# A graph network on one Trainium2 core: attention with pair signals and earlier logit sums, message passes with coarser signals

## The chip, the cores and the metric

One core of one Trainium2 chip. The metric is the device time of one launch in microseconds. The kernel is written by hand for the five engines: PE (TensorE), DVE (VectorE), ACT (ScalarE), POOL (GpSimd) and SP (SyncE), each with its own instruction stream, tied together by semaphores.

## The reference

A node table x (6250 x 256) and 100,000 edges sorted by destination go through four layers, each followed by a residual and a layer norm.

```python
# L0: two attention layers (H = 8 heads, C = 32), self loops added to the edges
alpha = a_i[dst] + a_j[src] + (edge and type terms)
alpha = where(alpha >= 0, alpha, 0.2 * alpha)
e = exp(alpha - segment_max(alpha, dst)[dst])
out = segment_sum(xs[src] * (e / segment_sum(e, dst)[dst]), dst) @ Wo + ...
# L1: convolution
m = (x @ W1)[src] * ((rbf @ Wr) * C[:, None]);  agg = segment_sum(m, dst)
# L2: relational
m = segment_sum(hW[edge_type, src], dst);  out = h @ sl_w.T + sl_b + m / maximum(deg, 1)
# L3: gated sums over dst -> src, weighted
```

## The kernel before, in words

**Tiling.** Edges lie in tiles of 128. Nodes lie in 50 tiles of 127 rows. A slot is a pair of an edge tile and a node tile that it touches; there are S = 832 slots in NG = 104 groups of GROUP = 8. Each gathered row tile x[b] holds one group; there are SETS = 4 of them. A product of a 128x128 one-hot (edge to local node) with the gathered rows gives a slot's sums, which DVE adds to the node tile's place in SBUF; the tile's number is a register that each engine loads from a table of slots (m.nrow).

**Attention** (phase_attention, L524 to L883, called for layers 1 and 2). Per group:
- POOL copies the group's source numbers to an index tile (L586) and issues eight indirect gathers of 264 columns (L590): features and the source's attention term. It may run four groups ahead, until the group's slot sums have been taken (o_ready, L585).
- SP loads the group's local destinations, broadcast over partitions (L605), and stores the first row of each slot's sums to a carry table (L615, L622).
- DVE builds the one-hot (onehot, L772) and its transpose (onehotT, L767). PE multiplies the transpose with the destinations' terms (dst_terms, L639); ACT picks the edge terms (pick_term, L707); DVE adds the three (logits_1, L781, and logits_2, L787), and logits_3 (L793) is the leaky function.
- For the segment maximum PE turns the logits and the flags "first edge of its node" (turn_logits, L648 and L649), DVE scans forward and back (scans, L800 to L806), PE turns the maxima back (turn_max, L655), DVE subtracts (shifts, L810 to L812), ACT takes exp (L713), and DVE multiplies the rows in four messages of two slots (L819).
- PE forms each slot's sums of AGG = 273 columns (slot_sums, L662), ACT copies them to SBUF (copy_sums, L720), DVE adds them (add, L828). Every slot has a signal of its own.

The order is written out by hand. PE's loop puts turn_logits, turn_max and dst_terms between the slot sums; DVE's period(g) mixes messages(g) with the adds of g - 1 and the logits, scans and shifts of g + 1. After 104 groups one more group is gathered, whose rows nothing sums.

```python
messages(g, b, 0); logits_1(g1, b1, t1); add_before(0); logits_2(g1, b1)
messages(g, b, 2); logits_3(g1, b1); add_before(1)
messages(g, b, 4); add_before(2); scans(g1, b1, 0); add_before(3); scans(g1, b1, 1); scans(g1, b1, 2)
messages(g, b, 6); add_before(4); shifts(g1, b1); add_before(5)
onehotT(g + 2, ...); add_before(6); add_before(7); onehot(g1, b1)
```

In layer 1 ACT also issues the zeroing of four tables in HBM (L693) ahead of its other work.

**Message passes** (phase_sum_messages, L1575 to L1754, run for "conv" and "rel"). POOL gathers (L1621), ACT makes the index tiles (L1693), DVE builds one-hots (L1715) from a counter row in PSUM, PE sums each slot (L1673), DVE adds from PSUM (L1735), one signal per slot and four PSUM banks. For conv, PE also forms filters (L1659), which DVE multiplies with the rows and the cutoff (L1724, L1726). For rel the rows have a column of ones, which counts a node's edges; phase_gate takes its maximum with 1 (L2140).

**The local destinations** are turned and stored once (phase_places, L886 to L917).

Of the kernel before, what the change touches and what calls it, by code (L numbers as in the profile page):

```python
# [524 lines left out]
def phase_attention(nc, m, d, l, sem):  # L525

# [3 lines left out]
    loc_ready = [sem(f"places_loaded{b}") for b in range(2)]  # L533
    terms_ready = sem("edge_terms_loaded")
    terms_picked = sem("slot_terms_picked")
    full_ready = sem("onehotT_ready")
    ai_ready = sem("dst_and_edge_terms")
    z_ready = sem("logit_sum")
    al_ready = sem("logits")
    pre_ready = sem("src_and_edge_terms")  # L540
# [9 lines left out]
    copied = sem("sums_copied")  # L550
    acc_done = sem("added")
    row_stored = [sem(f"carry_stored{b}") for b in range(2)]
    zeroed = sem("agg_zeroed")
    acc_zeroed = sem("tables_zeroed")
    BANKS = 4
    with ExitStack() as ctx:
# [3 lines left out]
        place = [sb(f"place{b}", [P, GROUP * P], BF16) for b in range(2)]  # L560
        terms = sb("terms", [P, TX * H])
# [3 lines left out]
        sums = [sb(f"sums{b}", [P, GROUP, AGG]) for b in range(2)]  # L565
        first = [sb(f"first{b}", [P, GROUP, H]) for b in range(2)]
# [3 lines left out]
        flag = sb("flag", [GROUP * H, P + 1])  # L570
        fwd = sb("fwd", [GROUP * H, P])
        mx = sb("mx", [GROUP * H, P])
        psA = ps("psA", [P, GROUP, H])
        psX = ps("psX", [GROUP * H, 2, P])
        psM = ps("psM", [P, GROUP, H])
        psO = [ps(f"psO{q}", [P, 512]) for q in range(BANKS)]
        NTURN = NG // SETS

        with nc.Block() as block:
            @block.gpsimd  # L580
            def _(pool):
                def gather(g, b, reused):
                    if reused:

                        pool.wait_ge(o_ready, (g - SETS + 1) * GROUP)  # L585
                    nc.gpsimd.tensor_copy(idx[b][:], m.src_slot[:, bass.ds(g * GROUP, GROUP)]).then_inc(idx_ready, 1)  # L586
# [10 lines left out]
                gather(NG, 0, True)  # L597
                pool.wait_ge(x_ready[0], 16 * GROUP * (NTURN + 1))

            @block.sync  # L600
            def _(sp):
# [4 lines left out]
                load_places(0, 0)  # L606
                load_places(1, 1)
                sp.dma_start(terms[:], d.terms[l - 1]).then_inc(terms_ready, 16)
                with sp.Fori(0, NG // 2 - 1) as it:
                    for b in range(2):  # L610
                        g = it * 2 + b
                        load_places(g + 2, b)

                        sp.wait_ge(copied, g * GROUP + GROUP + BANKS)
                        sp.dma_start(d.carry[bass.ds(g * GROUP, GROUP), :].rearrange("(o j) k -> o (j k)", o=1),  # L615
                                     sums[b][0:1, :, :].rearrange("o j k -> o (j k)")).then_inc(row_stored[b], 16)
                load_places(NG, 0)
                load_places(NG + 1, 1)
                for b in range(2):
                    g = NG - 2 + b  # L620
                    sp.wait_ge(copied, g * GROUP + GROUP + BANKS)
                    sp.dma_start(d.carry[g * GROUP:(g + 1) * GROUP, :].rearrange("(o j) k -> o (j k)", o=1),  # L622
                                 sums[b][0:1, :, :].rearrange("o j k -> o (j k)")).then_inc(row_stored[b], 16)
# [4 lines left out]
            def _(pe):  # L628
                regs = [pe.alloc_register(f"pe_n{l}_{j}") for j in range(GROUP)]
                pe.sem_inc(ai_ready, 1)  # L630

                def dst_terms(g, b):
                    pe.load(regs, m.nrow[0:1, bass.ds(g * GROUP, GROUP)])
                    ns = [pe.snap(r, min_val=0, max_val=NT - 1) for r in regs]

                    pe.wait_ge(z_ready, g + 1)
                    pe.wait_ge(full_ready, g + 3)
                    for j in range(GROUP):
                        ins = nc.tensor.matmul(psA[:, j, :], fullT[:, j, :], m.a_ij[:, bass.ds(ns[j] * (2 * H) + H, H)], start=True, stop=True)  # L639
                    ins.then_inc(ai_ready, 1)  # L640

                def turn_logits(g, b):

                    pe.wait_ge(al_ready, g + 2)
# [40 lines left out]
            def _(act):  # L685
# [17 lines left out]
                def pick_term(g, b, j, ts):  # L703
                    if j == 0:

                        act.wait_ge(pre_ready, g + 1)
# [1963 lines left out]
```

## Time and profile before

| | us |
|---|---|
| median of 3 runs | 8967.19 (8948.75 to 8969.27) |
| profiled execution, its time | 8918.31 |
| its span | 8916.6 |

| engine | busy us | share of the span |
|---|---|---|
| PE | 5961.4 | 67% |
| DVE | 4924.6 | 55% |
| ACT | 1820.4 | 20% |
| POOL | 4984.3 | 56% |

The mean granted TensorE clock is 0.733 of full speed. The span is the time from the first to the last instruction of the profiled execution. The busy shares are averages over stages; the windows by stage are read below. A line's group gives its busy time, the mean duration of one instruction in ns, and the idle time of its engine just before it with what ended it.

### The profile page before, as it was taken

The page shows a single profiled execution, that of the slowest core. Times are in us where ns is not written, and L with a number is a line of the kernel's source. Part 1 is how long each engine was busy: PE and PEld are TensorE (multiplying, and loading weights), DVE is VectorE, ACT ScalarE, POOL GpSimd, SP SyncE. Part 2 cuts the span into 40 slices and gives each one's busy share as a digit, 9 for nine tenths or more (in the row PEclk, how much of TensorE's full clock was granted, in tenths as well). Part 3 has the DMA queues.
Part 4 walks back from the last instruction along what each step waited for, and adds up shares of the span by engine and source line. Part 5 has one row for each costly group of instructions (what it writes and reads, how often), then busy time and mean ns, then how long its engine had stood idle before and what let it go on. Part 6 is the DMA issues. An engine that isn't in the chain of part 4 may idle for free. (4 is left out here: it accounts for less than half of the span.)

```text
span 8916.6 us, 114156 instructions
## 1 busy us (share of the span) xinstructions
PE 5961.4 (67%) x21566; PEld 4124.2 (46%) x21567; DVE 4924.6 (55%) x10802; ACT 1820.4 (20%) x6018; POOL 4984.3 (56%) x4428
## 2 busy tenths in 40 slices
PE   4547788757777777576777778955655566666650
PEld 2235555535555555356666634434444443333330
DVE  4247777767677777775444431144444644444438
ACT  0323333312333333121000011100000222222221
POOL 0057777720677777005777700057777288888870
PEclk7667767779777777765555559977777789889875
DMA  1473333322433333121111124433333366666665
GB/s 26 120 209 107 108 106 107 106 49 84 135 107 107 107 108 105 43 73 52 31 31 31 31 65 134 139 103 105 105 105 104 79 67 68 69 68 69 67 68 175
DMA packets 556640, 796.06 MB, mean 89 GB/s; under 512 B 97180, under 2 KB 430797, under 8 KB 555214
## 3 DMA queue, kind: packets, MB, share of 16 engines
q0 software_dynamic: 271168, 487.56, 27.0%
q1 hardware_dynamic: 258318, 280.98, 10.2%
q10 hardware_dynamic: 27092, 26.85, 1.1%
q8 instruction: 19, 0.31, 0.0%
q14 instruction: 43, 0.35, 0.0%
HBM read 543.23 MB, written 251.81 MB: 89 GB/s over the span
## 5 line engine op out<-in xcount | busy, mean ns | idle before, releaser
L590 POOL DMA_INDIRECT at_x<-table,at_idx x1680 | 1966.9, 1171 | 644.0 <-issue 459.4
L2217 POOL DMA_INDIRECT acc<-sc_rows,sc_idx x832 | 1356.6, 1631 | 298.4 <-DMA acc<-sc_rows,sc_idx 183.5
L1621 POOL DMA_INDIRECT rel_x<-rel_table,rel_idx x840 | 794.0, 945 | 966.0 <-DVE rel_x L1703 710.5
L662 PE MATMUL at_psO<-at_x,at_main 128*128 128x273 f32 x3328 | 1331.1, 550 | 0.0
L1621 POOL DMA_INDIRECT conv_x<-conv_table,conv_idx x840 | 805.6, 959 | 751.2 <-DVE conv_sums L1698 495.4
L720 ACT COPY at_sums<-at_psO 128x273 f32<-128x273 f32 x1664 | 642.1, 387 | 1738.0 <-PE at_psO L662 1675.5
L662 PEld LDWEIGHTS at_psO<-at_x,at_main 128*128 128x128 f32 x3328 | 807.5, 263 | 256.2 <-issue 62.8
L1673 PE MATMUL rel_psO<-rel_x,rel_hot 128*128 128x257 f32 x1664 | 612.7, 547 | 456.7 <-DMA rel_x<-rel_table,rel_idx 456.7
L2257 PE MATMUL sc_psR<-gated,sc_pick 128*128 x1664 | 591.7, 453 | 457.3 <-ACTq L2295 453.5
L828 DVE TENSOR_TENSOR agg<-agg,at_sums 128x273 f32 x1664 | 733.1, 441 | 49.2 <-DVE agg L828 4.0
L1673 PEld LDWEIGHTS rel_psO<-rel_x,rel_hot 128*128 128x128 f32 x1664 | 465.6, 287 | 604.3 <-issue 498.6
L2257 PEld LDWEIGHTS sc_psR<-gated,sc_pick 128*128 128x128 f32 x1664 | 298.5, 211 | 749.8 <-issue 741.2
L1735 DVE TENSOR_TENSOR rel_sums<-rel_sums,rel_psO 128x257 f32 x832 | 351.7, 423 | 492.2 <-PE rel_psO L1673 447.2
L1673 PE MATMUL conv_psO<-conv_msg,conv_hot 128*128 128x64 f32 x1664 | 409.4, 428 | 270.4 <-DVE conv_sums L1735 266.1
L819 DVE TENSOR_TENSOR at_x<-at_x 128x512 f32<-128x512 f32 x832 | 566.7, 681 | 0.3
L586 POOL COPY at_idx<-src_slot 128x8 int32 (+1 forms) x210 | 42.6, 203 | 935.6 <-POOLq L1378 445.2
L639 PE MATMUL at_psA<-a_ij,at_fullT 128*128 x3392 | 465.2, 273 | 116.5 <-DVE at_fullT L767 113.8
L639 PEld LDWEIGHTS at_psA<-a_ij,at_fullT 128*128 128x128 f32 x3392 | 449.1, 213 | 200.9 <-issue 200.9
L2293 ACT COPY sc_rows<-sc_psR 128x257 f32<-128x257 f32 x832 | 311.2, 374 | 1118.0 <-POOLq L2216 1098.6
L648 PE MATMUL at_psX<-ident,at_al 128*64 128x128 f32 x420 | 126.4, 397 | 597.9 <-DVE at_al L793 597.7
L1673 PEld LDWEIGHTS conv_psO<-conv_msg,conv_hot 128*128 128x128 f32 x1664 | 370.3, 327 | 309.5 <-DVE conv_sums L1735 304.8
L2360 DVE SCALAR_TENSOR_TENSOR sc_idxf<-sc_count,sc_delta 128x8 f32<-128x8 f32 x105 | 17.5, 167 | 713.0 <-POOLq L2216 712.6
(401 smaller groups left out, 9136.5 us busy)
## 6 DMA issues: line engine op xcount, KB each, us to landing
at_place<-places SPq DMA_DIRECT2D x212, 256.0 KB, 3.5
rel_table<-rt_rows SPq DMA_DIRECT2D x50, 1024.0 KB
at_x<-table,at_idx POOLq DMA_INDIRECT x1680
acc<-zeros ACTq DMA_DIRECT2D x4, 6553.5 KB, 59.4
la_t<-acc SPq DMA_DIRECT2D x40, 642.5 KB
conv_attr<-in_attr_T SPq DMA_DIRECT2D x840, 6.0 KB
conv_x<-conv_table,conv_idx POOLq DMA_INDIRECT x840, 2.4
rel_x<-rel_table,rel_idx POOLq DMA_INDIRECT x840, 2.7
```

The lines of the kernel that those rows point to most:

```text
L590: pool.indirect_dma_start(x[b][:, j, 0:TABW], None, d.table[0:NR, :], bass.IndirectOffsetOnAxis(ap=idx[b][:, j:j + 1], axis=0)).then_inc(x ...
L639: ins = nc.tensor.matmul(psA[:, j, :], fullT[:, j, :], m.a_ij[:, bass.ds(ns[j] * (2 * H) + H, H)], start=True, stop=True)
L662: nc.tensor.matmul(psO[j % BANKS][:, 0:AGG], main[b % 2][:, j, :], x[b][:, j, 0:AGG], start=True, stop=True).then_inc(o_ready, 1)
L720: nc.scalar.copy(sums[b % 2][:, j, :], psO[j % BANKS][:, 0:AGG]).then_inc(copied, 1)
L819: nc.vector.tensor_tensor(v, v, x[b][:, j:j + 2, D:D + H].unsqueeze(3).to_broadcast([P, 2, H, C]), ALU.mult).then_inc(rhs_ready, 1)
L828: nc.vector.tensor_tensor(to, to, sums[b % 2][:, j, :], ALU.add).then_inc(acc_done, 1)
L1621: pool.indirect_dma_start(x[b][:, j, 0:WIDE], None, table, bass.IndirectOffsetOnAxis(ap=idx[b][:, j:j + 1], axis=0)).then_inc(x_ready[b], 16)
L1673: nc.tensor.matmul(psO[j % BANKS][:, 0:K], hot[b % 2][:, j, :], rhs[:, j, :], start=True, stop=True).then_inc(o_ready, 1)
L1735: nc.vector.tensor_tensor(to, to, psO[j % BANKS][:, 0:K], ALU.add).then_inc(acc_done, 1)
L2217: pool.indirect_dma_start(d.acc[k][0:NR + P, :], bass.IndirectOffsetOnAxis(ap=idx[b][:, j:j + 1], axis=0), rows[b % 2][:, j, :], None, com ...
L2257: nc.tensor.matmul(psR[j % 4][:, 0:K], pick[b % 2][:, j, :], m.gated[:, bass.ds(ns[j] * K, K)], start=True, stop=True).then_inc(r_ready, 1)
L2293: nc.scalar.copy(rows[b % 2][:, j, :], psR[j % 4][:, 0:K]).then_inc(r_copied, 1)
```

## The change

In attention: POOL's index copy becomes a copy on ACT; the counter row for the one-hot is taken from PSUM; messages multiply with exps that ACT writes to PSUM (psE) beside those in the rows; DVE adds slot sums from PSUM, and ACT copies only their first row. PE sums edge, destination and source terms in PSUM (logit_sums) and ACT copies the result (copy_logits). Flags come from a new table in HBM that phase_places stores, for each of the eight heads. Slot sums signal once per two slots. PE runs two bf16 products of 128x512 on constant tiles four times a group (keep_busy). The 105th group is no longer gathered, in any of the passes; the last four groups are written out behind each loop. In the message passes o_ready comes once per 8 slots (conv) or 4 (rel), and the count of edges is a column of ones in the convolution's messages.

```diff
 phase_attention, POOL
-                        pool.wait_ge(o_ready, (g - SETS + 1) * GROUP)
-                    nc.gpsimd.tensor_copy(idx[b][:], m.src_slot[:, bass.ds(g * GROUP, GROUP)]).then_inc(idx_ready, 1)
+                        pool.wait_ge(o_ready, (g - SETS + 1) * PAIRS)
                     pool.wait_ge(idx_ready, g + 1)
...
 SP
                 def load_places(g, b):
                     sp.wait_ge(full_ready, g + 1)
...
+                    sp.wait_ge(mT_ready, g + 1)
+                    sp.dma_start(flag[b % 2][:, 0:P], d.flags[bass.ds(g * GROUP, GROUP), :, :].rearrange("s h p -> (s h) p")).then_inc(flag_ready[b % 2], 16)
...
 PE
-                def dst_terms(g, b):
+                def logit_sums(g, b, turn):
                     pe.load(regs, m.nrow[0:1, bass.ds(g * GROUP, GROUP)])
...
+                    nc.tensor.matmul(psA[:], m.ident[:], slot_terms[b % 2][:], start=True, stop=False, skip_group_check=True)
                     for j in range(GROUP):
...
+                    pe.wait_ge(x_ready[b], turn * (16 * GROUP) + 16 * GROUP)
+                    nc.tensor.matmul(psA[:], m.ident[:], x[b][:, :, D:D + H], start=False, stop=True, skip_group_check=True).then_inc(ai_ready, 1)
...
+                def pair_sums(g, b, p):
+                    pe.wait_ge(acc_done, (g * PAIRS + p) * 2 + 2)
+                    pe.wait_ge(rhs_ready, g * PAIRS + p + 1)
+                    for j in (2 * p, 2 * p + 1):
+                        ins = nc.tensor.matmul(psO[j % BANKS][:, 0:AGG], main[b % 2][:, j, :], x[b][:, j, 0:AGG], start=True, stop=True)
+                    ins.then_inc(o_ready, 1)
+                def keep_busy():
+                    for _ in range(2):
+                        nc.tensor.matmul(psK[:], keep_w[:], keep_x[:], start=True, stop=True)
...
+                def group(g, b, turn):
+                    g1, b1 = g + 1, (b + 1) % SETS
+                    keep_busy()
+                    if exists(g1):
+                        turn_logits(g1, b1)
+                    pair_sums(g, b, 0)
+                    keep_busy()
+                    pair_sums(g, b, 1)
+                    keep_busy()
+                    if exists(g1):
+                        turn_max(g1, b1)
+                    pair_sums(g, b, 2)
+                    if exists(g + 2):
+                        logit_sums(g + 2, (b + 2) % SETS, turn + (b + 2) // SETS)
+                    keep_busy()
+                    pair_sums(g, b, 3)
...
 ACT, in order per group: pick_terms(g + 3), copy_row 0 to 3, index(g + 4), exps(g + 1), copy_row 4 and 5, copy_logits(g + 2), copy_row 6 and 7
+                def exps(g, b):
...
+                    nc.scalar.activation(psE[:], shifted[:], ACT.Exp).then_inc(ex_ready, 1)
                     nc.scalar.activation(x[b][:, :, D:D + H], shifted[:], ACT.Exp).then_inc(ex_ready, 1)
+                    nc.scalar.copy(x[b][:, :, D + 2 * H:AGG], m.first[:, bass.ds(g * GROUP, GROUP)].unsqueeze(2)).then_inc(ex_ready, 1)
+                def copy_row(g, b, j):
...
+                    nc.scalar.copy(row0[b % 2][:, j, :], psO[j % BANKS][0:1, 0:AGG]).then_inc(copied, 1)
...
 DVE
-                    nc.vector.tensor_tensor(main[b % 2][:], m.iota[:, 0:P].unsqueeze(1).to_broadcast([P, GROUP, P]),
+                    nc.vector.tensor_tensor(main[b % 2][:], psI.unsqueeze(1).to_broadcast([P, GROUP, P]),
...
-                    nc.vector.tensor_tensor(to, to, sums[b % 2][:, j, :], ALU.add).then_inc(acc_done, 1)
+                    nc.vector.tensor_tensor(to, to, psO[j % BANKS][:, 0:AGG], ALU.add).then_inc(acc_done, 1)
...
+                    if exists(g1):
+                        leaky(g1, b1)
                     messages(g, b, 0)
+                    add(g - 1, b0, 4, ns); add(g - 1, b0, 5, ns)
                     messages(g, b, 2)
+                    add(g - 1, b0, 6, ns); add(g - 1, b0, 7, ns)
+                        scans(g1, b1, turn * 2 + (b + 1) // 2)
+                    ns = tiles_of(g)
+                        onehotT(g + 2, b + 2, turn * 2 + (b + 2) // 2)
                     messages(g, b, 4)
+                    add(g, b, 0, ns); add(g, b, 1, ns)
                     messages(g, b, 6)
+                        shifts(g1, b1)
+                    add(g, b, 2, ns); add(g, b, 3, ns)
+                        onehot(g1, b1)
...
 phase_places
+                for h in range(H):
+                    sp.dma_start(d.flags[0:FULL * P, h, :].rearrange("(c p) e -> p c e", p=P), flags[:, 0:FULL, :]).then_inc(stored, 16)
+                    sp.dma_start(d.flags[FULL * P:S + 2 * GROUP, h, :], flags[0:REST, FULL, :]).then_inc(stored, 16)
...
 phase_sum_messages
-    K = FILT if kind == "conv" else D + 1
+    K = FILT + 1 if kind == "conv" else D
-    BANKS = 4
+    PART = 1 if kind == "conv" else 2
+    BUFS = 2
+    PER = GROUP // PART
...
-                    pe.wait_ge(acc_done, i + 1)
+                    if j % PER == 0:
+                        pe.wait_ge(acc_done, n * PER + PER)
...
+                    if more:
+                        onehots(g + 1, b1)
+                    if kind == "conv" and more:
+                        messages(g + 1, b1, turn + 1 if b1 == 0 else turn)
+                    for j in range(GROUP):
+                        add(g, b, j, ns)
```

## Rows read from the trace of the kernel before

**Rows 1.** Windows by stage: stretch, its length, each engine's busy us, PEclk, DMA share, GB/s.

```profile
600.00:1800.00 1200.00, 935.17 (x3602) 664.25 (x3602) 889.85 (x2273) 413.08 (x1610) 907.96 (x854) 0.74 0.39 107
4200.00:5000.00 800.00, 596.18 (x2531) 557.15 (x2532) 338.71 (x873) 15.59 (x79) 606.90 (x634) 0.50 0.14 31
7200.00:8600.00 1400.00, 936.69 (x3268) 554.77 (x3267) 672.36 (x1354) 376.66 (x905) 1179.26 (x725) 0.88 0.63 68
5400.00:5800.00 400.00, 369.88 (x1004) 179.28 (x1002) 75.89 (x126) 60.20 (x125) 0.00 (x0) 1.00 0.42 137
2000.00:2100.00 100.00, 82.42 (x336) 51.13 (x335) 77.96 (x140) 29.59 (x86) 0.00 (x0) 0.97 0.16 44
```

**Rows 2.** Lines in 4200 to 5000 us and in 6000 to 6800 us, GpSimd's gathers.

```profile
L1621 POOL DMA_INDIRECT conv_x<-conv_table,conv_idx x634 | 607.8, 959 | 193.3 <-issue 193.3
...
L1621 POOL DMA_INDIRECT rel_x<-rel_table,rel_idx x641 | 605.9, 945 | 195.2 <-issue 183.4 <-PE rel_psO L1673 11.9
```

**Rows 3.** Lines in 700 to 1800 us, attention of layer 1.

```profile
L590 POOL DMA_INDIRECT at_x<-table,at_idx x696 | 817.4, 1174 | 267.2 <-issue 191.0 <-POOL at_idx L586 70.8 <-PE at_psO L662 5.5
L828 DVE TENSOR_TENSOR agg<-agg,at_sums 128x273 f32 x692 | 305.4, 441 | 18.6
L772 DVE TENSOR_TENSOR at_main<-iota,loc_m 128x1024 f32<-128x1024 f32 x87 | 105.9, 1217 | 0.0
L767 DVE TENSOR_SCALAR at_fullT<-at_place,pidx 128x1024 f32<-128x1024 bf16 x86 | 64.0, 744 | 0.0
L806 DVE TENSOR_TENSOR_SCAN at_mx<-at_flag,at_fwd 64x128 f32<-64x128 f32 x87 | 36.2, 416 | 3.0
L781 DVE TENSOR_TENSOR at_z<-at_x,at_slot_terms 128x64 f32<-128x64 f32 x87 | 19.6, 225 | 203.7 <-DMA at_x<-table,at_idx 203.7
```

**Rows 4.** Timeline, two long gathers: start, duration in us.

```profile
1406.55 2.11 POOL L590 DMA_INDIRECT at_x<-table,at_idx  x1 [0.31 <-issue]
...
4402.20 1.11 POOL L1621 DMA_INDIRECT conv_x<-conv_table,conv_idx  x1 [0.30 <-issue]
```

**Rows 5.** Timeline of DVE in one period of attention, layer 1.

```profile
1403.90 0.22 DVE L793 SCALAR_TENSOR_TENSOR at_al<-at_z 128x64 f32<-128x64 f32 x1
1404.04 0.44 DVE L828 TENSOR_TENSOR agg<-agg,at_sums 128x273 f32 x1
1404.40 0.68 DVE L819 TENSOR_TENSOR at_x<-at_x 128x512 f32<-128x512 f32 x1
```

**Rows 6.** Timeline of DVE, last attention add of layer 1, and relational one-hot.

```profile
1863.10 0.44 DVE L828 TENSOR_TENSOR agg<-agg,at_sums 128x273 f32 x1 [0.21 <-DVE agg L828]
...
6407.46 1.22 DVE L1715 TENSOR_TENSOR rel_hot<-rel_psI,loc 128x1024 f32<-128x1024 f32 x1 [0.66 <-issue]
```

**Rows 7.** Timeline of PE in attention: products at full clock, then at half clock.

```profile
1408.38 1.19 PE L662 MATMUL at_psO<-at_x,at_main 128*128 128x273 f32 x4
...
1410.09 1.95 PE L639 MATMUL at_psA<-a_ij,at_fullT 128*128 x16 [0.51 <-DVE at_fullT L767]
...
1419.68 2.19 PE L662 MATMUL at_psO<-at_x,at_main 128*128 128x273 f32 x4
...
1421.66 3.42 PE L639 MATMUL at_psA<-a_ij,at_fullT 128*128 x16
```

**Rows 8.** Lines of the whole span, PE's 512-column products of the relational tables.

```profile
L1951 PE MATMUL rt_psO<-rt_wr,rt_hT 128*128 128x512 f32 x800 | 353.3, 595 | 0.0
```

**Rows 9.** Timeline and DMA issues: starts and ends of the two attention layers.

```profile
447.24 87.39 ACTq L693 DMA_DIRECT2D acc<-zeros  x4
542.01 0.69 DVE L819 TENSOR_TENSOR at_x<-at_x 128x512 f32<-128x512 f32 x1
...
2286.06 0.76 DVE L819 TENSOR_TENSOR at_x<-at_x 128x512 f32<-128x512 f32 x1
...
3611.30 0.44 DVE L828 TENSOR_TENSOR agg<-agg,at_sums 128x273 f32 x1 [0.21 <-DVE agg L828]
...
acc<-zeros ACTq DMA_DIRECT2D x4, 6553.5 KB, 59.4
```

More of the change, by code:

```diff
@@ L533, in phase_attention @@
     loc_ready = [sem(f"places_loaded{b}") for b in range(2)]
+    flag_ready = [sem(f"flags_loaded{b}") for b in range(2)]
     terms_ready = sem("edge_terms_loaded")
@@ L560, in phase_attention @@
         place = [sb(f"place{b}", [P, GROUP * P], BF16) for b in range(2)]
+        flag = [sb(f"flag{b}", [GROUP * H, P + 1]) for b in range(2)]
         terms = sb("terms", [P, TX * H])
@@ L564, in phase_attention @@
         main = [sb(f"main{b}", [P, GROUP, P]) for b in range(2)]
-        sums = [sb(f"sums{b}", [P, GROUP, AGG]) for b in range(2)]
-        first = [sb(f"first{b}", [P, GROUP, H]) for b in range(2)]
+        row0 = [sb(f"row0{b}", [1, GROUP, AGG]) for b in range(2)]
         z = sb("z", [P, GROUP, H])
@@ L596, in _ @@
                         gather(it * SETS + b, b, True)
-                gather(NG, 0, True)
-                pool.wait_ge(x_ready[0], 16 * GROUP * (NTURN + 1))
+                for b in range(SETS):
+                    pool.wait_ge(x_ready[b], 16 * GROUP * NTURN)
             @block.sync
@@ L684, in _ @@
+                turns(pe, group)
             @block.scalar
@@ L741, in _ @@
+                turns(act, group)
                 if l == 1:
@@ L783, in logits_2, with leaky @@
-                def logits_2(g, b):
-                    dve.wait_ge(pre_ready, g + 3)
-                    dve.wait_ge(ai_ready, g + 2)
-                    nc.vector.tensor_tensor(z[:], psA[:], z[:], ALU.add).then_inc(z_ready, 1)
-                def logits_3(g, b):
+                def leaky(g, b):
                     dve.wait_ge(z_ready, g + 2)
-                    dve.wait_ge(cols_ready, g + 1)
+                    if not (isinstance(g, int) and g == 0):
+                        dve.wait_ge(xT_ready, g)
+                        dve.wait_ge(shift_ready, g)
@@ L808, in shifts @@
                 def shifts(g, b):
                     dve.wait_ge(m_ready, g + 1)
[L810 to L812 removed]
+                    if not (isinstance(g, int) and g == 0):
+                        dve.wait_ge(ex_ready, 3 * g)
@@ L870, in _ @@
+                dve.wait_ge(agg_zeroed, 1)
+                leaky(0, 0)
                 onehotT(1, 1, 0)
-                for step in range(3):
-                    scans(0, 0, step)
+                scans(0, 0, 0)
                 shifts(0, 0)
-                for b in range(SETS):
-                    period(b, b, 0, b > 0)
-                with dve.Fori(1, NTURN) as it:
-                    for b in range(SETS):
-                        period(it * SETS + b, b, it, True)
+                turns(dve, period, 1)
@@ L879, in _ @@
                 ns = tiles_of(NG - 1)
[L880 removed]
+                for j in range(GROUP // 2, GROUP):
                     add(NG - 1, SETS - 1, j, ns)
[L882 removed]
+                dve.wait_ge(acc_done, S + BANKS)
 def phase_places(nc, m, d, sem):
@@ L893, in phase_places @@
         rows = sb("rows", [P, SCH, P], BF16)
+        flags = sb("flags", [P, SCH, P])
         psum = [ps(f"ps{b}", [P, 4, P]) for b in range(2)]
+        psF = [ps(f"psF{b}", [P, 4, P]) for b in range(2)]
         FULL = (S + 2 * GROUP) // P
@@ L1627, in _ @@
                         gather(it * SETS + b, b)
-                gather(NG, 0)
-                pool.wait_ge(x_ready[0], 16 * GROUP * (NTURN + 1))
+                for b in range(SETS):
+                    pool.wait_ge(x_ready[b], 16 * GROUP * NTURN)
             if kind == "conv":
```

381 lines of the change are left out of this document (193 added, 188 removed).

## The prediction

> **What bounds the kernel now.** I read the busy table by stage first, because the shares of the whole span mix nine stages [rows 1]. Two attention layers of 104 groups, the convolution and the relational pass are all paced by gathers that GpSimd issues, eight per group. In the convolution and the relational pass the reader should see how little DVE has to do, 339 of 800 us in the convolution [rows 1], while gathers follow each other without a wait: they cost 0.945 and 0.959 us [rows 2], and 0.30 of issue stands before each, so a group takes 8 x 1.25 = 10.0 and 10.1 us. In 700 to 1800 us of attention 696 gathers, 87 groups, run: 1100 / 87 = 12.64 us per group, and DVE's longest wait is for those rows, 203.7 us or 2.3 per group [rows 3]. So POOL bounds attention too, and its 12.64 is 8 x 1.25 = 10.0 plus two extras: the index copy on POOL, whose gather waits 70.8 / 87 = 0.81 instead of 0.30 and which takes 0.20 itself, 0.71 together, and slower gathers, (1.174 - 0.945) x 8 = 1.83 [rows 3]. The remainder, 0.1, is waiting for PE.
>
> **Why gathers are slow in attention.** The long ones run while DVE reads two SBUF operands: one of 2.11 us spans a message and an add; in the convolution the one long gather of a group, 1.11, lies over L1726, its only such operation [rows 4]. Per group attention has about 8.3 us of them (8 adds of 0.441, 4 messages of 0.68, the one-hot 1.217, z, leaky, the second scan) [rows 3, 5]: 1.83 / 8.3 = 0.22 us lost per us, against 0.11 / 0.69 = 0.16 in the convolution [rows 2]. The change puts one operand of messages, one-hot and adds into PSUM. Left are leaky and the second scan, 0.64 us, and the transposed one-hot of 0.744, which reads one SBUF operand. I price the three at 0.25 us per group; bounds 0 and their full 1.4 us. POOL's new floor is 10.25 us. The Trainium skill, page "SBUF — State Buffer", section "Who interferes with whom", says that a tensor_tensor with two SBUF inputs meets only GpSimd work that reads SBUF, and infers that descriptor writing needs the other interface; by that none of the 1.83 would go. The 1.11 us gather over L1726 speaks against it.
>
> **DVE in the new period.** I use start-to-start times, since operations overlap by some 0.08 us: leaky 0.14 and an add 0.36 between their starts [rows 5], a message 0.68 less 0.08. An add behind an add waits for it and starts 0.65 later [rows 6]; the new order has four such pairs, 0.65 + 0.36 = 1.01 each. Likewise the scans cost 0.44 (the second waits for it) and 0.34, the transposed one-hot 0.66, the two shifts 0.27, the one-hot 1.14 [rows 3]. Register loads are hidden at the period's start behind the one-hot, but the new second load follows a 0.42 us scan: in the relational pass the same load leaves 0.66 idle after an add [rows 6], and 0.10 for the lost overlap makes 0.76 more (bounds 0 and 1.1). Sum: 0.14 + 4 x 0.60 + 4 x 1.01 + 0.78 + 0.66 + 0.27 + 1.14 + 0.76 = 10.2 us. Gone are first, z twice, flag and its column copy, so DVE's two old waits (rows, maxima) were its slack and little remains.
>
> **The chain that I expect to take over.** Before, the destination terms were summed a group early and DVE added the rest. Now logit_sums(g+2) stands on PE behind pair 2 of g and ends in ACT's copy, which leaky(g+2) opens the next period with. So one period holds: from leaky to the end of message 4 on DVE, 0.14 + 0.60 + 1.01 + 0.60 + 1.01 + 0.44 + 1.10 (scan plus register load) + 0.66 + 0.68 = 6.24; pair 2 on PE, 1.19; PE idle while it loads registers, 0.51; the two identity products 0.4 (four short records; the sixteen below stand 0.12 apart); sixteen logit records, 1.95; ACT's copy 0.26; three hand-overs of 0.05. Together 10.70 us at the full clock [rows 5 to 7]. At the half clock pair 2 takes 2.19, the sixteen 3.42 and the identities 0.8: 2.9 us more [rows 7]. The other paths have room: POOL may issue four groups ahead and waits for pair 3 only, some 4 us of slack; the maxima are due 3 us after the second scan and need 0.43; ACT has eight picks of 0.2, eight row copies of 0.39, three columns and a load, about 7 us, and its copy of a row is done before DVE's adds. SP gains a 32 KB flag load per group, queued behind a wait for the maxima of an earlier group; the store of the carry rows stands behind it and is needed two groups later. These I cost at nothing: POOL's or DVE's period covers them, and each would show as a wait if it is late.
>
> **PE's load and clock.** Four times two 128x512 bf16 products are added per group into a bank that nothing reads. No row has such a product. A record of an f32 product of 512 columns, two of which make one product, keeps PE busy for 353.3 / 800 = 0.44 us at the full clock [rows 8]; at half of that, since an f32 record of 273 columns takes 0.27 to 0.30 [rows 7] and so streams its columns more than once, a bf16 product is about 0.21, bounds 0 and 0.44. I take 8 x 0.21 = 1.7 us per group (3.4 at the half clock). PE then has 16 x 0.28 + 1.95 + 0.4 + 0.8 for the two turns + 1.7 + 0.5 = 9.8 us at full clock, and 16 x 0.53 + 3.42 + 0.8 + 1.3 + 3.4 = 17.4 at half clock. The granted clock decides. It was 0.74 in attention with PE busy 78%, 0.88 in the scatter at 67%, 0.97 in a stretch at 82%, 1.00 in the table stage at 92%, and 0.50 throughout the convolution, whose products are narrow, at 75% [rows 1]. The added products are wide and lie evenly in the group, so I take 0.95: the half clock a tenth of the time. The period is 10.70 + 0.1 x 2.9 = 10.99 us.
>
> **Start and end of each layer.** In layer 1 ACT issues 26 MB of zeroes for 87.39 us [rows 9]. The index copies move from POOL to ACT, behind that: the first gather starts at about 535.5 instead of 448. Rows of group 0 land 10 + 2.4 later, of group 1 at 558, and the first period starts at 559 against 542 now. 104 x 10.99 = 1143, plus 4 of drain, ends at 1706; the last add now ends at 1863.5: -157.5 [rows 6, 9]. Layer 2 has no such wait; DVE's 11.43 us memset moves but stays ahead of the first logits, and rows of group 1 land at about 2287, the first period's start then against 2286 now; 2287 + 1143 + 4 = 3434 against 3611.7: -177.7 [rows 9].
>
> **The other edits.** The convolution and the relational pass stay at POOL's 10.1 and 10.0 us, since POOL keeps its pace there and DVE has time to spare [rows 1, 2]; signals per 8 or 4 slots lengthen only the tail. The extra 105th gather group goes. Of its 10 us the convolution spends some 3 again on the last group's eight adds, which no longer run beside it: -7; the relational pass 4 on adds that wait for four slots: -6 (bounds for each 0 and -10). Counting edges in the convolution drops one small operation (L781's 0.225 is the nearest) in each of the gate's ten chunks: -2. The flag table is stored eight times, 3.5 MB in 16 DMAs, and SP holds the stage's end for it: at the zeroes' rate, 26.2 MB / 87.4 us [rows 9], 12 us, beside which the 16 issues lie; its 512-byte pieces are half the zeroes' 1028, up to twice that, 24. I take 17, nearer the middle since fixed costs per piece are unknown, and 4 for seven more transposes and three copies: +21.
>
> Sum: -157.5 - 177.7 - 7 - 6 - 2 + 21 = -329.2. The profiled execution took 8918.3 us (span 8916.6), so it would take 8589.1. It lies 48.9 below the median of the three runs, 8967.2; against that, which I forecast, it is **8638**. A measurement of this kernel tells apart about 0.3%, 27 us.
>
> **Rivals**, each as a period, 208 groups at 8638 + 208 x (period - 10.99):
> - *POOL still bounds* (0.21). If register loads and copies hide, the chain falls below 10.25: 8484. For it: each term of the chain was read with its waits; against it: DVE alone sums to 10.2.
> - *Gathers stay slow* (0.05). Not the two-operand work held them but the transposed one-hot, which stays, so only the index copy leaves POOL: 12.64 - 0.71 = 11.93, 8834. Two long gathers under two-operand work alone speak against it [rows 4]. It is what the Trainium skill's page "SBUF — State Buffer" would make of this change.
> - *The clock stays near 0.74* (0.08). A clock of 0.74 is the half clock for 0.52 of the time: 10.70 + 0.52 x 2.9 = 12.2, 8890.
> - *Added products make PE the bound, slower than before* (0.08). If the clock does not hold and PE never idles, a group takes 1 / ((1-f)/9.8 + f/17.4) us for a share f of half clock. The break-even period is 10.99 + 329.2/208 = 12.57, at f = 0.51, clock 0.75: the present one. At f = 0.6 it is 13.3, 9118. For it: PE is now 78% busy at that same clock. Against: a saturated PE was granted 1.00.
> The main case has 0.58.
>
> **How the numbers follow.** The likeliest case gives 8638. The range reaches to POOL's floor with a little for the flag store, 8470, and to slow gathers, 8830; beyond lie the low clock and the slower case. Faster by over 0.3% hold all cases but the last: 0.90, with 0.02 for a mix that ends within 0.3%; slower 0.08.
>
> **What would show it.** Right: 0.95 us gathers, gathers 1.3 to 1.4 apart with a wait for PE or the slots' sums once per group; DVE's leaky waiting for ACT's copy; PE clock above 0.9 in attention; first gather at 535. Wrong: a clock under 0.8; gathers over 1.1 us; attention starts 10.2 us apart with DVE waiting for rows (the POOL case); a places stage above 40 us; a wait of the scans for flags.

## The result and the profile after

The kernel after took 8935.4 us (median of 20 runs), the one before 8951.9 in the same rounds: ratio 0.9975, 95% interval 0.9963 to 0.9986. That is within 0.3%, where 8638 us were forecast. The profiled execution of after is 8943.65 us, span 8942.0: it is slower than the profiled one of before (8918.3), though the medians stand the other way. So the question is where some 310 of the 329 us of forecast gain went.

The windows of after by stage, of the same stretches as [rows 1] and one more in attention 2 (columns as there):

```profile
600.00:1800.00 1200.00, 1084.16 (x4601) 754.15 (x4602) 837.53 (x1821) 467.24 (x2013) 749.80 (x767) 0.81 0.41 111
2300.00:3500.00 1200.00, 1061.48 (x4476) 740.22 (x4476) 823.92 (x1770) 458.81 (x1977) 745.82 (x763) 0.79 0.41 113
4200.00:5000.00 800.00, 567.83 (x2499) 544.29 (x2499) 344.33 (x862) 15.59 (x79) 609.19 (x627) 0.50 0.16 31
```

In attention TensorE is now busy for 90% where it was 78%, and GpSimd for 62% where it was 76%. 767 GpSimd instructions are 96 groups in 1200 us, 12.5 us each; before, it was 12.64 us a group. The lines of after in 700 to 1700 us (80 groups), to be read against [rows 3]:

```profile
L609 POOL DMA_INDIRECT at_x<-table,at_idx x642 | 628.1, 978 | 373.6 <-issue 192.1 <-PE at_psO L684 181.5
L875 DVE TENSOR_TENSOR agg<-agg,at_psO 128x273 f32 x640 | 278.9, 436 | 93.9 <-DVE agg L875 63.4 <-ACT at_row L765 30.5
L840 DVE SCALAR_TENSOR_TENSOR at_al<-at_z 128x64 f32<-128x64 f32 x80 | 18.0, 225 | 156.8 <-ACT at_z L751 156.8
...
L684 PE MATMUL at_psO<-at_x,at_main 128*128 128x273 f32 x1281 | 436.7, 470 | 98.5 <-DVE agg L875 96.9
L689 PE MATMUL at_psK<-at_keep_x,at_keep_w 128*128 128x512 bf16 x640 | 233.3, 452 | 0.0
```

GpSimd's part of the prediction came true: a gather takes 978 ns instead of 1174, the index copy is gone from GpSimd, and for 181.5 / 80 = 2.3 us a group GpSimd stands waiting for slot sums. It no longer sets the pace. DVE's leaky waits 156.8 / 80 = 2.0 us a group for ScalarE's copy of the logits, as foreseen. Not foreseen is the fourth row: TensorE waits 96.9 / 80 = 1.2 us a group for the adds. A period is the time from one leaky function on DVE to the next. One period of after in the timeline (start, duration in us):

```profile
1401.36 0.23 DVE L840 SCALAR_TENSOR_TENSOR at_al<-at_z 128x64 f32<-128x64 f32 x1 [2.03 <-ACT at_z L751]
...
1401.72 2.03 PE L684 MATMUL at_psO<-at_x,at_main 128*128 128x273 f32 x4
...
1403.79 0.66 ACT L765 COPY at_row<-at_psO 1x273 f32<-1x273 f32 x2 [2.46 <-PE at_psO L684]
...
1404.31 0.44 DVE L875 TENSOR_TENSOR agg<-agg,at_psO 128x273 f32 x1 [0.52 <-ACT at_row L765]
...
1406.80 0.75 DVE L826 TENSOR_SCALAR at_fullT<-at_place,pidx 128x1024 f32<-128x1024 bf16 x1 [0.63 <-issue]
...
1407.47 0.68 DVE L866 TENSOR_TENSOR at_x<-at_x,at_psE 128x512 f32<-128x512 f32 x1
...
1408.71 0.44 DVE L875 TENSOR_TENSOR agg<-agg,at_psO 128x273 f32 x1 [0.21 <-ACT at_row L765]
...
1409.28 1.18 PE L684 MATMUL at_psO<-at_x,at_main 128*128 128x273 f32 x4 [0.56 <-DVE agg L875]
...
1410.41 0.41 PE L660 MATMUL at_psA<-at_slot_terms,ident 128*128 128x64 f32 x2
...
1410.65 1.90 PE L662 MATMUL at_psA<-a_ij,at_fullT 128*128 x16
...
1413.31 0.22 DVE L840 SCALAR_TENSOR_TENSOR at_al<-at_z 128x64 f32<-128x64 f32 x1 [1.16 <-ACT at_z L751]
```

Message 4 ends at 1408.15, but pair 2 starts at 1409.28. `pair_sums` waits for `acc_done` as well: with four banks, pair 2 (slots 4 and 5) writes the banks of pair 0. Adds 0 and 1 of the same group free these, and DVE does them behind message 4; add 1 ends at 1409.15. In the kernel before, ScalarE's copies freed the banks. This period is 11.95 us. It is not one at the full clock: the windows of its first and of its last part show a granted clock of 0.57 and of 0.92.

```profile
1401.36:1406.40 5.04, 5.04 (x14) 2.86 (x13) 3.83 (x9) 2.17 (x10) 1.96 (x3) 0.57 0.20 55
1408.15:1413.31 5.16, 4.60 (x29) 3.63 (x29) 3.57 (x9) 1.93 (x9) 3.94 (x5) 0.92 0.63 165
```

So the four records of pair 3 of the group before, at 1401.72, take 2.03 us where they take 1.19 at full clock, and add 6, at 1404.31, waits 0.52 us for the copy of its row that stands behind them.

**By stage.** From the first DMA issue of each stage to that of the next, in the two traces (these sum to the difference of the spans, +25.4):

| stage | before, us | after, us | difference |
|---|---|---|---|
| all ahead of attention 1 | 447.2 | 469.5 | +22.3 |
| attention 1 | 1417.3 | 1406.8 | -10.6 |
| carry and projection 1 | 230.0 | 257.7 | +27.6 |
| from there to attention 2 | 168.3 | 168.1 | -0.1 |
| attention 2 | 1349.9 | 1335.6 | -14.3 |
| carry and projection 2 | 258.5 | 265.8 | +7.3 |
| from there to the convolution | 211.5 | 211.3 | -0.1 |
| convolution pass | 1076.6 | 1076.4 | -0.2 |
| from there through the relational pass | 1760.2 | 1756.2 | -4.0 |
| the rest | 1997.2 | 1994.6 | -2.6 |

The projection stage, which the change does not touch, took 27 us longer in layer 1. Its window before, then after:

```profile
1966.00:2094.00 128.00, 106.65 (x400) 65.93 (x400) 96.79 (x161) 33.71 (x100) 0.00 (x0) 0.89 0.18 51
```
```profile
1977.00:2134.00 157.00, 139.32 (x400) 84.05 (x400) 96.82 (x161) 34.97 (x101) 0.00 (x0) 0.67 0.14 42
```

The same 400 products at a granted clock of 0.67 instead of 0.89, with DVE's and ScalarE's busy time almost unchanged. In layer 2 it was 0.68 before and 0.64 after, +7 us. The 0.89 is the exception: in the traces of after and of the eleven experiments below, the stage of layer 1 had 0.60 to 0.73 and took 149 to 172 us, and b3, whose attention is that of before, had 0.67 and 158. So the profiled execution of before was fast by some 28 us in this one stage, which is most of the 34 us by which it lies under its median, and the +27.6 says nothing of the change. What sets the clock of this stage is not shown.

### The profile page after: what moved, and what is told of

The parts are those of the page before. It is cut to its first block and busy times, and to the rows that moved or that the text cites. A ratio compares the mean times of both kernels' runs of the same rounds, so it can differ in the third digit from the quotient of the medians.

```text
span 8942.0 us, 114148 instructions
## 1 busy us (share of the span) xinstructions
PE 6288.6 (70%) x23568; PEld 4316.3 (48%) x23569; DVE 4789.7 (54%) x9732; ACT 1926.0 (22%) x6808; POOL 4599.6 (51%) x4186
## 5 line engine op out<-in xcount | busy, mean ns | idle before, releaser
L609 POOL DMA_INDIRECT at_x<-table,at_idx x1664 | 1626.2, 977 | 1976.2 <-ACT at_idx L726 1009.1
L684 PE MATMUL at_psO<-at_x,at_main 128*128 128x273 f32 x3328 | 1136.7, 471 | 244.9 <-DVE agg L875 240.2
L1732 PE MATMUL rel_psO<-rel_x,rel_hot 128*128 128x256 f32 x1664 | 607.6, 544 | 466.6 <-DMA rel_x<-rel_table,rel_idx 394.5
L875 DVE TENSOR_TENSOR agg<-agg,at_psO 128x273 f32 x1664 | 725.4, 436 | 246.1 <-DVE agg L875 166.5
L765 ACT COPY at_row<-at_psO 1x273 f32<-1x273 f32 x1664 | 543.0, 374 | 599.7 <-PE at_psO L684 593.5
L1797 DVE TENSOR_TENSOR rel_sums<-rel_sums,rel_psO 128x256 f32 x832 | 349.8, 420 | 503.4 <-PE rel_psO L1732 405.6
L689 PE MATMUL at_psK<-at_keep_x,at_keep_w 128*128 128x512 bf16 x1664 | 609.7, 454 | 0.0
L1732 PE MATMUL conv_psO<-conv_msg,conv_hot 128*128 128x65 f32 x1664 | 381.7, 421 | 309.8 <-DVE conv_msg L1786 293.6
L866 DVE TENSOR_TENSOR at_x<-at_x,at_psE 128x512 f32<-128x512 f32 x832 | 566.1, 681 | 1.6 <-issue 1.6
L1716 PE MATMUL conv_psF<-w_radial,conv_attr 12*128 12x64 f32 x1664 | 381.8, 419 | 20.2 <-DMA conv_attr<-in_attr_T 20.2
```

The source lines that it names most:

```text
L609: pool.indirect_dma_start(x[b][:, j, 0:TABW], None, d.table[0:NR, :], bass.IndirectOffsetOnAxis(ap=idx[b][:, j:j + 1], axis=0)).then_inc(x ...
L684: ins = nc.tensor.matmul(psO[j % BANKS][:, 0:AGG], main[b % 2][:, j, :], x[b][:, j, 0:AGG], start=True, stop=True)
L689: nc.tensor.matmul(psK[:], keep_w[:], keep_x[:], start=True, stop=True)
L765: nc.scalar.copy(row0[b % 2][:, j, :], psO[j % BANKS][0:1, 0:AGG]).then_inc(copied, 1)
L866: nc.vector.tensor_tensor(v, v, psE[:, j:j + 2, :].unsqueeze(3).to_broadcast([P, 2, H, C]), ALU.mult).then_inc(rhs_ready, 1)
L875: nc.vector.tensor_tensor(to, to, psO[j % BANKS][:, 0:AGG], ALU.add).then_inc(acc_done, 1)
```

## The experiments

Beside e1, e2, e4 and e5 the kernel before took 8958.1 us, beside e3, e6, e7 and e8 8963.9, and beside b1 to b3 8937.5; each ratio is to its own. So a difference in us between runs of the first two groups is uncertain by some 6 us.

Theory A: a chain through DVE and TensorE sets the period, and its missed link is pair 2's wait for adds 0 and 1. Theory B: TensorE's own work and its clock set it. Theory C: the place of DVE's operands does not matter to the gathers. The prediction drew it from the Trainium skill, page "SBUF — State Buffer", section "Who interferes with whom", which infers that descriptor writing by GpSimd is out of reach of a tensor_tensor.

**e1, no products.**

```diff
 def keep_busy():
-    for _ in range(2):
+    for _ in range(0):
```

> The kernel after without the eight added 128x512 products of a group in the attention (L689; they feed nothing). Theory A (a chain sets the period: leaky, messages, adds 0 and 1, pair 2, logit sums, copy, leaky): the products stand in none of its links, so the time does not fall; the granted clock falls from 0.80 towards the 0.74 of before, and the links on TensorE get longer with it: 8935 to 9010 us, TensorE idle for 3 us of a group. Theory B (TensorE's own work sets the period; it waits for nothing but the pair 2 stop of 1.2 us a group): the products are 233.3 us of 80 groups = 2.9 us a group, and the period falls from 12.5 by 1 to 2.9 us, less what the clock takes back: 8350 to 8750 us.

Measured: 8943.8 us, 0.9979 of before (0.9961 to 0.9997): the same as after. TensorE in 700 to 1700 us of e1:

```profile
L684 PE MATMUL at_psO<-at_x,at_main 128*128 128x273 f32 x1284 | 519.0, 553 | 156.8 <-DVE agg L875 156.6
```

2.9 us of a group's work are gone and the period stays at 12.5: TensorE now waits 156.6 / 80 = 2.0 us for the adds. The granted clock of this window fell from 0.81 to 0.72. B falls as far as TensorE's own work goes. Its other half stands: part of the chain runs on TensorE and gets longer at a lower clock. The adds' row shows what the products cost:

```profile
L875 DVE TENSOR_TENSOR agg<-agg,at_psO 128x273 f32 x644 | 280.3, 435 | 68.1 <-DVE agg L875 61.2 <-ACT at_row L765 7.0
```

They wait 7.0 us for rows here and 30.5 in after. So the 0.52 us of add 6 in the period above belongs to the products and the half clock ahead of pair 3, not to the banks. The products buy clock, and pay for it just as much: the table under e3 has the two sides.

**e2, logit sums first.**

```diff
-                    pair_sums(g, b, 2)
                     if exists(g + 2):
                         logit_sums(...)
+                    pair_sums(g, b, 2)
...
-                    copy_row(g, b, 4)
-                    copy_row(g, b, 5)
                     if exists(g + 2):
                         copy_logits(g + 2, (b + 2) % SETS)
+                    copy_row(g, b, 4)
+                    copy_row(g, b, 5)
```

> The kernel after with the logit sums of group g+2 ahead of pair 2 of group g on TensorE, and their copy ahead of rows 4 and 5 on ScalarE. Theory A: pair 2 and its wait for adds 0 and 1 leave the chain; the logit sums start behind onehotT (1407.43 on the trace, where they started at 1410.41), so the period falls from 12.5 to 11.0 to 11.6 us, 208 groups: 8620 to 8750 us, at about the same clock. Theory B (TensorE's work alone): its work is the same, only the 98.5 us of idle time in 80 groups (1.2 us a group) can go: at most -250 us, and nothing if another wait takes its place: 8690 to 8935 us.

Measured: 8505.5 us, 0.9488 (0.9462 to 0.9514). The same work on every engine in another order gives 430 us; that is under the range of either theory. The gathers of e2 in 700 to 1700 us:

```profile
L609 POOL DMA_INDIRECT at_x<-table,at_idx x717 | 697.8, 973 | 219.6 <-issue 219.6
```

GpSimd waits for nothing but its own issue any more: it bounds the stage, which is the case that the prediction had priced at 8484. One period runs from leaky at 1397.96 to leaky at 1408.16, 10.2 us.

**e3, six banks.** Pair 2 gets two banks of its own. Pairs 0, 1 and 3 keep their banks, and pairs 1 and 3 their waits; pair 0 now waits only for adds 0 and 1 of the group before, where it waited for 4 and 5. There are no products, and the messages read the exps from x, which frees the two banks and saves ScalarE one of its two exps. The looser wait of pair 0 could show ahead of message 4, where the table below has 0.12 us less than in e1.

```diff
-        psK = ps("psK", [P, 512])
-        psE = ps("psE", [P, GROUP, H])
-        psO = [ps(f"psO{q}", [P, 512]) for q in range(BANKS)]
+        psO = [ps(f"psO{q}", [P, 512]) for q in range(6)]
+        BANK_OF = [0, 1, 2, 3, 4, 5, 2, 3]
+        FREED = [-6, 0, -2, 4]
+        LEAD = 8
...
-                    pe.wait_ge(acc_done, (g * PAIRS + p) * 2 + 2)
+                    pe.wait_ge(acc_done, g * GROUP + (FREED[p] + LEAD))
```

> The kernel after in its own order of work, without the products and with six banks for the slot sums, so that pair 2 has two banks to itself and waits for message 4 alone, no longer for adds 0 and 1 (the room comes from the products' bank and from the exps' bank: the messages multiply by the exps in SBUF). Beside e1, which has the old four banks. If the bank wait is the missed link: on the trace of after message 4 ended at 1408.15 and pair 2 began at 1409.28, so at least 1.1 us of a group go, at most the 1.96 us that TensorE stood still in e1 (156.8 us of 80 groups): period 12.4 to 10.5 to 11.3 us, 8540 to 8720 us. If it is only that pair 2 stands ahead of the logit sums, whenever it starts, or TensorE's clock: no faster than e1's 8944 us by more than 50 us.

Measured: 8532.7 us, 0.9522 (0.9501 to 0.9543), a little under the range, and 411 us under e1 (some 410 by the ratios), with after's order of work kept. So it is the wait, not the place of pair 2. In e3's timeline pair 2 starts 0.05 us behind message 4:

```profile
1397.19 0.68 DVE L867 TENSOR_TENSOR at_x<-at_x 128x512 f32<-128x512 f32 x1
...
1397.92 1.19 PE L685 MATMUL at_psO<-at_x,at_main 128*128 128x273 f32 x4 [0.29 <-DVE at_x L867]
...
1401.72 0.22 DVE L841 SCALAR_TENSOR_TENSOR at_al<-at_z 128x64 f32<-128x64 f32 x1
...
1407.12 0.68 DVE L867 TENSOR_TENSOR at_x<-at_x 128x512 f32<-128x512 f32 x1
```

From the end of message 4 (1397.87) to leaky are 3.85 us, from leaky to the end of the next message 4 6.08: 9.9 us, both stretches at a granted clock of 1.00. That is below the pace of GpSimd's gathers (1012 ns here, with the messages' exps in SBUF: 8 x 1.31 = 10.5 us). The means over every period that begins in 700 to 1600 us, in us, from the starts and ends of leaky, message 4 and pair 2 in each trace:

| | periods | leaky to end of message 4 | from there to pair 2 | pair 2 to next leaky | period | granted clock |
|---|---|---|---|---|---|---|
| forecast | | 6.24 | 0.05 | 4.41 | 10.99, with 0.29 for the half clock | 0.95 |
| after | 71 | 6.54 | 1.13 | 4.81 | 12.49 | 0.82 |
| e1 | 71 | 6.14 | 1.13 | 5.20 | 12.48 | 0.73 |
| e3 | 84 | 6.02 | 0.08 | 4.46 | 10.56 | 0.84 |

In after and e1 the part between message 4 and pair 2 is 1.13 in every one of these periods, whatever the clock. After against e1: the products lengthen the first part by 0.40 and shorten the last by 0.39. e3 against e1: of 1.92 us, 1.05 are the wait itself, 0.12 lie ahead of message 4, and 0.74 lie between pair 2 and leaky. At full clock that last part is no shorter in e3 (4.01) than in e1 (3.87), so the 0.74 is the clock's: from message 4 to leaky the granted clock was 0.77 in e1 and 0.91 in e3. Why it rose when the wait went is not tested.

**e4, operands back in SBUF.**

```diff
-    nc.vector.tensor_tensor(main[b % 2][:], psI.unsqueeze(1)...
+    nc.vector.tensor_tensor(main[b % 2][:], m.iota[:, 0:P].unsqueeze(1)...
...
-    nc.vector.tensor_tensor(v, v, psE[:, j:j + 2, :]...
+    nc.vector.tensor_tensor(v, v, x[b][:, j:j + 2, D:D + H]...
```

> The kernel after with the two operands that it had moved to PSUM back in SBUF: the one-hots compare m.iota, and the messages multiply by the exps in x. If two SBUF operands on VectorE are what made the gathers slow before (1174 ns mean), L609 goes from 978 ns back to 1100 to 1200 ns; GpSimd then needs 10.0 + 1.3 to 1.8 = 11.3 to 11.8 us a group, which is under the period of 12.5: the time stays at 8935 to 8990 us. If the gathers were slow for another reason (the index copy on GpSimd itself, which is gone), L609 stays at 980 ns and the time at 8935 us.

Measured: 8942.8 us, 0.9984 (0.9971 to 0.9997). Its gathers:

```profile
L609 POOL DMA_INDIRECT at_x<-table,at_idx x638 | 695.8, 1091 | 303.8 <-issue 184.0 <-PE at_psO L684 119.8
```

1091 ns against 978 in after: C falls. The same page of the Trainium skill has tensor_tensors with two SBUF inputs meet GpSimd work that reads SBUF, and a gather does read its index tile, at_idx, from there. So the rows speak against the inference on descriptor writing as the prediction used it, and which part of a gather is held up is not shown. The 0.9 us a group come out of GpSimd's waiting, so in the kernel after they cost nothing.

**e5, e1 and e2 together.**

> Both edits together: no products, and the logit sums first. Theory A: as e2, with a lower clock (0.74 or less): 8650 to 8800 us. Theory B: both gains add up, as far as the 10.25 us of GpSimd's eight gathers and VectorE's 10.2 us allow: 8450 to 8600 us. If the clock falls to 0.6 with the idle TensorE, its 7.9 us at full clock becomes 11 to 12 us: no faster than e2.

Measured: 8469.0 us, 0.9455 (0.9426 to 0.9483). That lies in the range written for B and under A's, but not for B's reason: the products gave nothing in e1, and GpSimd, whose pace was the floor of that range, bounds attention as in e2. The intervals of e2 and e5 meet. In the two traces 36 us lie in the projection stages, 400 products each; first e2 and then e5, of layer 1:

```profile
1742.00:1916.00 174.00, 154.64 (x400) 92.20 (x400) 96.38 (x159) 35.36 (x100) 0.00 (x0) 0.60 0.13 39
```
```profile
1743.00:1896.00 153.00, 131.97 (x400) 80.07 (x400) 96.73 (x161) 34.66 (x100) 0.00 (x0) 0.71 0.15 45
```

From their first transfer to that of the next stage they take 172 and 150 us in layer 1, and 171 and 156 in layer 2, at 0.60 and 0.68. That does not show that the products cost clock later on: b1, b2 and e6, which have none, each had 0.60 in one of their two layers too, and took 171 or 172 us there. In attention itself the clock was 0.91 with the products and 0.80 without (700 to 1500 us), at the same pace.

**e6, e5 with the operands in SBUF** (e4's edit on e5).

> e5 (no products, logit sums first) with the one-hots' iota and the messages' exps read from SBUF, as in e4. In e5 GpSimd's gathers follow each other without a wait (10.04 us a group). If two SBUF operands on VectorE slow them, now it costs: e4 showed 1091 ns for 978, so 8 x 0.11 = 0.9 us a group at least, up to 1.6 us as VectorE is busier: 8469 + 190 to 330 = 8660 to 8800 us. If the place of the operands did not matter once the gathers bound the stage: 8469 us.

Measured: 8642.0 us, 0.9638 (0.9617 to 0.966), gathers of 1084 ns for 966 in e5: 8 x 0.118 x 208 = 196 us by the gathers, and 173 measured (167 with each against its own before), a little under the range.

**e7, index copy on GpSimd** in e5, as before.

```diff
+                    nc.gpsimd.tensor_copy(idx[b][:], m.src_slot[:, bass.ds(g * GROUP, GROUP)]).then_inc(idx_ready, 1)
                     pool.wait_ge(idx_ready, g + 1)
...
-                    if exists(g + SETS):
-                        index(g + SETS, b, turn + 1)
```

> e5 with the index copy back on GpSimd, as in the kernel before. If GpSimd is the bound in e5: 0.71 us a group (what the copy and its wait took there before) x 208 = +148 us: 8600 to 8630 us. If VectorE or the chain is as near as that: under +50 us.

Measured: 8642.1 us, 0.9639 (0.9611 to 0.9667), +173 (167 likewise), a little over the range. In 700 to 1500 us of e7:

```profile
L610 POOL DMA_INDIRECT at_x<-table,at_idx x576 | 557.3, 968 | 221.4 <-issue 158.3 <-POOL at_idx L606 58.6 <-PE at_psO L685 4.6
L606 POOL COPY at_idx<-src_slot 128x8 int32 x72 | 22.3, 310 | 0.2
```

The copy takes 0.31 and its gather waits 58.6 / 72 = 0.81 in place of 0.30: 0.82 us x 208 = 171. e6 and e7 put a price on two parts of the change once GpSimd bounds the stage. In the kernel after the first is worth nothing (e4); the second was not taken out there alone, but its 0.82 us would lie within the 2.3 us that GpSimd waits.

**e8, the zeroes and the memset of agg moved** in e5.

```diff
@@ phase_attention, scalar
-                    for k in range(K_ACC):
-                        act.dma_start(d.acc[k]...)
@@ phase_sum_messages, sync, kind "rel"
+                    for k in range(K_ACC):
+                        sp.dma_start(d.acc[k]...)
@@ phase_attention, vector
+                nc.vector.memset(m.agg[:], 0.0).then_inc(agg_zeroed, 1)
+                dve.wait_ge(agg_zeroed, 1)
                 dve.wait_ge(iota_ready, 1)
```

> e5 with the four stores of zeroes taken from ScalarE's queue at the start of attention 1 (82.4 us, ahead of which no index copy could run) to SyncE's queue in the rel stage, and with the memset of agg (11.43 us) ahead of the first one-hots. In e5 attention 1 is 77 us longer than attention 2. If that is the queue: 8469 - 77 - 0 to 20 = 8370 to 8395 us. If the stores only move their cost to the rel stage's gathers (26 MB more in it): 8395 to 8470 us.

Measured: 8378.6 us, 0.9349 (0.9327 to 0.9372), the fastest of all: 6.5% under the kernel before. Both attention layers now take 1095 us, where e5 had 1178 and 1101; the gathers of the relational pass took 952 ns on average in both, and its stage 1754 and 1755 us, so the stores cost nothing there.

**b1 and b2: single parts of the change in the kernel before.** b1 moves the index copies to ScalarE, b2 puts the one-hots' iota into PSUM as well.

```diff
@@ b1
-                    nc.gpsimd.tensor_copy(idx[b][:], m.src_slot[:, bass.ds(g * GROUP, GROUP)]).then_inc(idx_ready, 1)
+                            nc.scalar.copy(idx[b][:], m.src_slot[:, bass.ds((g + SETS) * GROUP, GROUP)]).then_inc(idx_ready, 1)
@@ b2, beside it
+        psI = ps("psI", [P, P])
-                    nc.vector.tensor_tensor(main[b % 2][:], m.iota[:, 0:P].unsqueeze(1)...
+                    nc.vector.tensor_tensor(main[b % 2][:], psI[:].unsqueeze(1)...
```

> The kernel before with one edit of the change alone: the index copies on ScalarE (ahead of slot sum 4 of a group; the first four ahead of the zeroes). If GpSimd bounds the attention before, as the prediction read it (12.64 us a group = 10.0 + 0.71 index copy + 1.83 slow gathers), the copy's 0.71 to 0.81 us a group go: 208 x 0.71 = -148 us, 8950 to 8800 us. If another chain stands close behind GpSimd already in the kernel before (as it does in the one after, 12.5 us): -0 to -40 us.

> b1 with the one-hots' iota in PSUM as well. If GpSimd bounds it still and its gathers are slow from VectorE's two SBUF operands, they get faster by a part of the 1174 - 977 ns: 0.03 to 0.1 us each, 0.3 to 0.8 us a group: another -60 to -160 us, 8640 to 8740 us. If the gathers do not care: as b1.

Measured: b1 8866.9 us, 0.9913 (0.988 to 0.9946); b2 8809.9 us, 0.9846 (0.9816 to 0.9875); before was 8937.5 there. Gathers in 700 to 1700 us, b1 and then b2:

```profile
L589 POOL DMA_INDIRECT at_x<-table,at_idx x647 | 803.1, 1241 | 197.2 <-issue 184.4 <-PE at_psO L661 12.8
```
```profile
L590 POOL DMA_INDIRECT at_x<-table,at_idx x673 | 798.7, 1187 | 205.1 <-issue 190.1 <-PE at_psO L662 14.9
```

GpSimd did bound the kernel before (it waits 12.8 us for slot sums in 1000 us of b1), but b1 gave 71 us, half of the 148. The gathers got slower, 1241 ns for 1174: 8 x 0.067 = 0.54 us a group came back out of 0.71 to 0.8. That more of GpSimd's time lies beside DVE's two-operand work when it never pauses for a copy would explain it, but is not tested. b2 took 54 ns off a gather and 57 us off the time; it missed its range of 8640 to 8740, since b1 had fallen short.

**b3, the message passes alone:** `phase_attention` and `phase_places` of before in the kernel after.

> The kernel after with attention and places of the kernel before: the message passes' signals and the edge count in the convolution alone. By the steps of the prediction: conv -7, rel -6, gate -2, in all -15 us beside before. By the stages of the two traces, where GpSimd's gathers bind both passes before and after (1073.2 and 1073.3 us, 1061.4 and 1057.8 us): 0 to -7 us.

Measured: 8921.6 us, 0.9983 (0.9966 to 1.0), 16 us under before, at the edge of what can be told. It agrees with the -15 of the prediction and, with that interval, with the -7 of the two traces.

## Why the prediction was wrong

- **GpSimd's part** was right: gathers 978 ns (0.945 plus a little was expected), and in e5, where they bound, 626 gathers in 800 us, 10.2 us a group for the 10.25 forecast. One size was off in form: what two-operand work costs a gather is not a fixed 1.83 us of a group; it was larger where GpSimd paused less (b1).
- **The chain** is the step that failed. It was summed as leaky to message 4, then pair 2 at once, with 0.05 for the hand-over. Who frees the banks was counted nowhere: the change hands this from ScalarE's copies to DVE's adds, and DVE does adds 0 and 1 behind message 4. That is 1.13 us in each period of after, and e3, which takes the wait away and keeps the order, runs 411 us faster than e1. The rest of the chain was summed well: where after ran wholly at full clock, the part ahead of message 4's end took 6.17 for 6.24, and pair 2 to leaky 3.87 for 4.41 (21 periods for each), since the register load that I had counted there lies in the wait. That makes 11.17 at full clock for 10.70. That a row's copy is done before its add, costed at nothing, did not hold either: in after add 6 waits 0.32 us on average.
- **The clock** is the second term, and nearly as large. It was forecast at 0.95 and is 0.81 and 0.79 in the two layers, which lifts the period from 11.17 to 12.49, 1.32 us where 0.29 were put. Of the 1.50 us that the forecast of 10.99 missed, 1.08 are the wait and 1.03 the clock, less 0.61 that the rest of the chain was shorter. With the bank wait and the forecast clock the period would have been some 11.5 us, an estimate from these numbers (11.17 + 0.29). A pair of products takes 0.59 us at full and 1.06 at half clock, 2.9 us busy per group (233.3 / 80), where 1.7 were put at full clock. e1 shows that the products neither help nor hurt in the end. No run holds the clock and takes the wait away, so how far the two are one cause stays open: in e3 the clock of attention rose with the wait gone, 0.84 for 0.73 in e1, without any products.
- **The start of the layers.** Layer 1's first period was to start 17 us later than before within its stage, and did (111.8 us into it, 94.9 before). In layer 2 it starts 14 us later (37.3 for 23.3), not 1: the memset of agg starts only when the first one-hots are done and is waited for at once:

```profile
2316.22 1.22 DVE L831 TENSOR_TENSOR at_main<-at_psT,loc_m 128x1024 f32<-128x1024 f32 x1
2320.23 11.43 DVE L911 MEMSET agg<- 128x13650 f32 x1 [2.79 <-issue]
2331.70 0.22 DVE L840 SCALAR_TENSOR_TENSOR at_al<-at_z 128x64 f32<-128x64 f32 x1
```

  From first period to the end of the stage, 104 groups take 1295 and 1298 us, for 1322 and 1327 before. So the loop gave 28 us a layer, and 17 and 14 went back at its start.
- **The other edits** were right in sum: all ahead of attention 1 +22 for +21; the passes and the gate -7 in the traces and -16 in b3 (-30 to 0) for -15. The convolution alone gave nothing where 7 were expected.
- **The rivals.** That GpSimd still bounds (8484) is the right picture of e2 (8505) and e5 (8469), not of after. The low clock (8890) came nearest: its mechanism, the chain made longer by the half clock, is there, but for the 0.81 that was measured its own sum gives 10.70 + 0.38 x 2.9 = 11.8 us, and the bank wait is missing from it. A product-bound TensorE was near the facts, busy 90% at a clock of 0.8, but e1 excludes it as the cause. Slow gathers: excluded by the rows of after, and by e4 and e6 for the reason behind them.

## What to carry to other kernels

When work on a shared buffer is cut from one engine, ask who frees the buffer now and what stands ahead of that on its queue: a chain must be summed with the waits for space as well as those for data. When an engine stands still behind such a wait and the work behind it on its queue is due earlier than what it waits for, swap the two; here that one swap gave 430 us (e2), and the parts of the change that had seemed worthless (e6, e7: some 170 us each) then paid. A part that shows no gain may only lie behind another bound.

## What was not expected of the hardware

- A tensor_tensor of DVE with two SBUF operands slows gathers that GpSimd issues: 978 to 1091 ns (e4), 966 to 1084 ns (e6), from moving one operand of messages and one-hots alone.
- Where no index copy stood between the groups, the gathers of the same kernel were slower: 1241 ns for 1174 (b1). Why was not tested.
- Wide products that nothing reads raised the clock of their own stage from 0.72 to 0.81 and left the time as it was (e1, after).
- One stage of 400 products, the same in every kernel here, had a granted clock of 0.60 to 0.73 in twelve traces and 0.89 in a thirteenth, 149 to 172 us and 128 (projection of layer 1). A difference of 20 us between two profiled executions can come from there alone. What sets it was not tested.
